# A four-layer gated network on one core: product-key queries ahead, gelus beside tiles, the rest weight behind the next scores, dispatch weights on GpSimd

**Profile.** The page is one execution under the profiler, slowest core; times in us unless marked ns, Lnnn a source line. Parts: engine busy times, 40 slices in busy tenths (PEclk is TensorE's granted clock), DMA queues, the critical chain, the costliest instruction groups (busy, mean ns, idle before and its releaser), DMA issues.

```text
span 2243.3 us, 39062 instructions
## 1 busy us (share of the span) xinstructions
PE 2040.8 (91%) x15561; PEld 1519.5 (68%) x15561; DVE 1248.2 (56%) x2725; ACT 738.0 (33%) x1481; POOL 509.6 (23%) x742
## 2 busy tenths in 40 slices
PE   7998799979999999978986999979999999998787
PEld 3555688835579999955542566768867767774687
DVE  4664122269963222238659888677714545554586
ACT  3432111134321111234423443222234333422563
POOL 3322200066525000037413223200000000000365
PEclk9998899989989999989998999989999999998799
DMA  3003677511034599912001111863100000000000
GB/s 99 2 2 138 242 287 287 186 53 47 20 114 147 211 332 333 327 43 90 11 20 57 75 57 76 301 262 111 59 1 1 1 1 1 1 20 1 3 16 22
DMA packets 64183, 227.37 MB, mean 101 GB/s; under 512 B 13826, under 2 KB 38914, under 8 KB 49027
## 3 DMA queue, kind: packets, MB, share of 16 engines
q1 hardware_dynamic: 59396, 212.29, 26.5%
q0 software_dynamic: 4608, 12.59, 1.7%
HBM read 183.43 MB, written 41.42 MB: 100 GB/s over the span
## 4 chain that ended last, share of the span: by engine, by line
PE 76%; DVE 13%; issue 5%; ACT 3%; POOL 2%; DMA 1%; SPq 0%; DVEq 0%; POOLq 0%; ACTq 0%
PE bank L1285 15%; PE bank L1299 7%; PE bank L917 6%; PE bank L1886 5%; PE bank L1827 5%; PE bank L464 4%; PE bank L487 3%; PE bank L138 3%; PE bank L424 3%; PE bank L975 3%; PE bank L985 3%; PE bank L910 3%; PE bank L460 2%; PE bank L498 2%; PE bank L2282 2%
## 5 line engine op out<-in xcount | busy, mean ns | idle before, releaser
L1285 PE MATMUL bank<-block_T,expert_w 128*128 128x128 f32 (+1 forms) x2352 | 279.5, 277 | 1.6 <-issue 1.6
L1285 PEld LDWEIGHTS bank<-block_T,expert_w 128*128 128x128 f32 (+1 forms) x2352 | 271.0, 188 | 14.0 <-issue 9.3
L1489 DVE TENSOR_TENSOR hidden<-silu,bank 128x256 f32<-128x256 f32 x202 | 78.5, 390 | 283.7 <-ACT silu L1376 283.7
L155 POOL TENSOR_SCALAR ln_var_eps<-ln_mean_var 128x1 f32<-128x1 f32 x128 | 30.8, 241 | 775.4 <-DVE ln_mean_var L150 775.1
L1376 ACT ACTIVATE silu<-bank 128x256 f32<-128x256 f32 x202 | 72.5, 359 | 403.1 <-PE bank L1285 401.7
L1299 PE MATMUL bank<-expert_w,hidden 128*128 128x256 f32 (+1 forms) x588 | 141.6, 383 | 0.0
L627 DVE TENSOR_REDUCE row_max<-bank 128x4 bf16<-128x512 f32 x192 | 122.7, 680 | 10.4 <-PE bank L446 10.0
L1774 PE MATMUL bank<-phiT,x_normed_T 128*128 128x512 f32 x256 | 123.2, 627 | 0.0
L1827 PE MATMUL bank<-x_normed,dispatch 128*128 128x256 f32 x512 | 118.5, 387 | 3.0 <-DVE dispatch L1978 3.0
L1087 DVE RECIPROCAL recips<-bank 128x512 f32<-128x512 f32 x32 | 107.4, 3358 | 21.8 <-PE bank L975 21.8
L569 ACT ACTIVATE probsT<-bank 128x512 f32<-128x512 f32 x128 | 69.5, 594 | 150.6 <-PE bank L464 149.8
(11 more groups left out here) (298 smaller groups left out, 4130.8 us busy)
## 6 DMA issues: line engine op xcount, KB each, us to landing
expert_w<-in_L_experts SPq DMA_DIRECT2D x39, 1536.0 KB, 9.0
expert_w<-in_L_experts SPq DMA_DIRECT2D x23, 2176.0 KB, 8.9
combine_exp_rows<-slot_logits SPq DMA_DIRECT2D x16, 1024.0 KB, 3.9
expert_w<-in_expert_w SPq DMA_DIRECT2D x11, 1024.0 KB, 8.0
dispatch<-combine_exp_rows SPq DMA_DIRECT2D x10, 1024.0 KB, 5.5
block_rows<-sorted_x SPq DMA_DIRECT2D x62, 128.0 KB, 8.7
sorted_y<-block_out SPq DMA_DIRECT2D x62, 128.0 KB, 8.9
slot_logits<-combine_exp_rows SPq DMA_DIRECT2D x6, 1024.0 KB, 4.8
```

The lines of the kernel that those rows point to most:

```text
L1285: mm = t.matmul(c.banks[o][0:m, at:at + P], w[:, col:col + m], x_in[:, k, :], start=k == 0, stop=k == KD - 1)
L1489: v.tensor_tensor(self.hid[s % 2][0:m, gr[0]:gr[0] + len(gr), :], self.silu[number % 2][0:m, 0:size].rearrange("p (c t) -> p c t", t=P), c ...
```

**Timings so far.**

| what | value |
|---|---|
| median of 3 runs (lowest, highest) | 2244.4 us (2243.78, 2249.95) |
| the profiled execution: time, span in the profile | 2244.59 us, 2243.3 us |
| busy share PE, PEld, DVE, ACT, POOL | 91%, 68%, 56%, 33%, 23% |
| chain that ended last | PE 76%, DVE 13%, issue 5%, ACT 3%, POOL 2% |
| TensorE's granted clock, whole span | 0.954 of 2.4 GHz |

**Reference program.**

```python
# soft mixture: 64 experts, 32 slots each
logits = (jnp.einsum('tzd,ed->tze', x, phi_w) + phi_b).reshape(t, z, n, p)
D = jax.nn.softmax(logits, axis=3)
C = jax.nn.softmax(logits, axis=2)
X_tilde = jnp.einsum('tznp,tzd->npd', D, x)
...
Y = jnp.einsum('tznp,npH->tzH', C, Y_tilde)

# last attention
E = jnp.einsum('bhqd,bhkd->bhqk', Q, K)
E = jnp.where(key_padding_mask[:, None, None, :], -jnp.inf, E)
A = jax.nn.softmax(E / jnp.sqrt(jnp.float32(KEY_SIZE)), axis=-1)
Yp = jnp.einsum('bhqk,bhkd->bhqd', A, V)

# product-key mixture: 8 heads, two sets of 32 keys, the best 4 of each
q = (hidden_states @ Wq + bq).reshape(B, S, H, QD)
mean = q.mean(axis=(0, 1, 2))
var = q.var(axis=(0, 1, 2))
q = (q - mean) / jnp.sqrt(var + EPS_BN) * bn_gamma + bn_beta
q0 = _l2norm(q[..., :HALF])
q1 = _l2norm(q[..., HALF:])
s0 = jnp.einsum('bshq,kq->bshk', q0, k0)
s1 = jnp.einsum('bshq,kq->bshk', q1, k1)
ts0, ti0 = jax.lax.top_k(s0, DTK)
ts1, ti1 = jax.lax.top_k(s1, DTK)
...
eh = jax.nn.gelu(eh, approximate=False)
out = jnp.einsum('bshko,bshk->bso', up, eh * w)
```

**Patch.** Four parts, which don't depend on each other.

1. Soft mixture: `dve_dispatch` keeps the sum and the reciprocal, written to one of two tiles `one_over_expert_sum`; GpSimd multiplies the whole tile of 2048 columns after its subtraction, as soon as both halves' reciprocals are there. VectorE waits, before it sums tile b, that GpSimd has finished tile b-2.
2. Of the 16 query products 12 (those of the first 1536 tokens) are made in units 30 to 36 of the wide attention, in the banks of `turn`: 1, 1, 2, 2, 3, 2 and 1 of them, ahead of the output projection in even units. ScalarE copies them there, VectorE takes their statistics in units 34 and 36. The queries of two groups lie at the high end of SBUF, which the attention leaves free.
3. Of the eight gelus two are made ahead of the tiles and six in tiles 2, 3, 6, 7, 10 and 11, on TensorE between the output and the turned expert weights, on ScalarE at the end of the tile, behind the squares.
4. The rest weight of tile b-1 is summed behind the score multiply of tile b.

```diff
@@ WideAttention.pe, unit u (act and dve alike, with ahead_act and ahead_dve)
             for x in self.behind[u]:
                 self.pe_project(x)
+            self.ahead.ahead_pe(u)
             if u >= 4 and u % 2 == 0 and u // 2 - 2 < B:
                 self.pe_out_project(u // 2 - 2)
@@ Soft.dve_dispatch
         v.wait_ge(*self.disp_exped.at(4 * b + 2 * h + 2))
+        if b >= 2 and h == 0:
+            v.wait_ge(*self.disp_made.at(b - 1))
         v.tensor_reduce(sums, part, AX.X, ALU.add).then_inc(*c.vstep.up())
         v.wait_ge(*c.vstep.now())
-        v.reciprocal(sums, sums).then_inc(*c.vstep.up())
-        v.wait_ge(*c.vstep.now())
-        v.tensor_tensor(part, part, sums[:, :, None].to_broadcast([P, n, PSLOT]), ALU.mult).then_inc(*(self.disp_made if h else c.vstep).up())
+        v.reciprocal(self.ginv[b % 2][:, h * n:(h + 1) * n], sums).then_inc(*self.inverted.up())
@@ Soft.pool
             g.tensor_tensor(m, m, spread(self.smax), ALU.subtract).then_inc(*self.less_slot.up())
+            g.wait_ge(*self.inverted.at(2 * b + 2))
+            m = by_expert(self.disp[b % self.nd])
+            g.tensor_tensor(m, m, self.ginv[b % 2][:, :, None].to_broadcast([P, NEXP, PSLOT]), ALU.mult).then_inc(*self.disp_made.up())
@@ Peer
+        self.early = {30: (0,), 31: (1,), 32: (2, 3), 33: (4, 5), 34: (6, 7, 8), 35: (9, 10), 36: (11,)}
+        self.early_stats = {34: range(0, 6), 36: range(6, 12)}
...
+    def ahead_pe(self, u):
+        if u == 30:
+            self.c.nc.tensor.wait_ge(*self.loaded.at(12))
+        for n in self.early.get(u, ()):
+            self.pe_query(n, self.c.turn(("peer", "query", n)))
...
+    def gelus_beside(self, b):
+
+        return (2 * (b // 4) + b % 4,) if b % 4 >= 2 and b < B - 4 else ()
@@ Peer.pe
-        for n in range(3):
+        for n in range(2):
             self.pe_gelu(n)
...
-        for n in range(3, 8):
-            self.pe_gelu(n)
...
             if b >= 3:
                 self.pe_out(b - 3)
+            for n in self.gelus_beside(b):
+                self.pe_gelu(n)
             if 1 <= b <= B:
                 self.pe_experts(b - 1)
@@ Peer.act
-        for n in range(8):
+        for n in range(2):
             self.act_gelu(n)
...
             if b + 2 < B:
                 self.act_queries(b + 2)
+            for n in self.gelus_beside(b):
+                self.act_gelu(n)
@@ Peer.dve_choice
                         self.inv[b % 2][:, :, None].to_broadcast([P, NG, NKEY]), ALU.mult).then_inc(*self.s_kept.up())
+        if b >= 1:
+            self.dve_rest(b - 1)
         v.wait_ge(*self.s_kept.at(b + 1))
@@ Peer.dve_experts
-        if b == 0:
-            v.wait_ge(*self.gelu_kept.at(8))
+        if b % 4 == 0:
+            v.wait_ge(*self.gelu_kept.at(b // 2 + 2))
@@ Peer.dve
+            if b == B:
+                self.dve_rest(B - 1)
...
-            if b < B:
-                self.dve_rest(b)
```

More of the change, by code:

```diff
@@ L1066, in act @@
                 self.act_project(x)
+            self.ahead.ahead_act(u)
     def dve_max(self, u):
@@ L1121, in dve @@
                 self.dve_normalize(u - 2)
+            self.ahead.ahead_dve(u)
             if u >= 4 and u % 2 == 0 and u // 2 - 2 < B:
@@ L1729, in begin @@
         self.gmax, self.gsum = t("expert_max", [P, NEXP], BF16), t("expert_sum", [P, NEXP])
+        self.ginv = [t("one_over_expert_sum", [P, NEXP]) for _ in range(2)]
         self.smax, self.ssum = t("slot_max", [P, PSLOT]), t("slot_sum", [P, PSLOT])
@@ L2171, in __init__, with ahead_act, ahead_dve @@
         self.keys = t("keys", [P, 32])
+        self.qst = t("q_stats", [P, self.QT, 4, 6])
+        self.q = [t("queries_T", [P, self.QT, 512])]
         self.weights_end = c.at
         assert c.at - c.floor <= 3 * KD * HEADS * QD * 4
+        self.q += [c.high("queries_T", [P, self.QT, 512]) for _ in range(2)]
+        self.low = c.limit
         self.loaded = c.named("peer_weights", 16)
-    def ahead_dve(self):
-        pass
+        self.q_made, self.q_kept, self.q_stat = c.named("peer_queries"), c.named("peer_queries_kept"), c.named("query_stats")
+        self.early = {30: (0,), 31: (1,), 32: (2, 3), 33: (4, 5), 34: (6, 7, 8), 35: (9, 10), 36: (11,)}
+        self.early_stats = {34: range(0, 6), 36: range(6, 12)}
+        self.q_bank = {}
+    def ahead_pe(self, u):
[3 more added lines that the diff above has]
+            self.pe_query(n, self.c.turn(("peer", "query", n)))
+    def ahead_act(self, u):
+        if u == 30:
+            self.c.nc.scalar.wait_ge(*self.loaded.at(12))
+        for n in self.early.get(u, ()):
+            self.act_query(n)
+    def ahead_dve(self, u):
+        for n in self.early_stats.get(u, ()):
+            self.dve_query_stat(n)
     def ahead_sp(self):
@@ L2298, in pe @@
         self.misc_n = 0
-        t.wait_ge(*self.loaded.at(12))
-        for g in range(4):
-            t.wait_ge(*c.of_tile(c.xnT_ready, self.s, 4 * g + 3))
-            for m in range(QT):
-                n = g * QT + m
-                c.take(n % 4)
-                for k in range(KD):
-                    mm = t.matmul(c.banks[n % 4], self.wq[:, k, m * P:(m + 1) * P], c.xnT[:, k, g * 512:(g + 1) * 512],
-                                  start=k == 0, stop=k == KD - 1)
-                mm.then_inc(*self.q_made.up())
-                c.freed[n % 4] = self.q_kept.at(n + 1)
+        for n in range(3 * QT, 4 * QT):
+            c.take(n % 4)
+            self.pe_query(n, n % 4)
         bank = self.misc("keys")
@@ L2612, in program @@
     peer = Peer(c)
-    last = WideAttention(c, 3, soft, peer, SBUF_END)
+    last = WideAttention(c, 3, soft, peer, peer.low)
     soft.behind = peer.front = last
```

48 lines of the change are left out of this document (28 added, 20 removed).

**Outcome.** Change in run time: -2.6%.

| what | before | after |
|---|---|---|
| median (lowest, highest) of 4 runs, us | 2245.15 (2243.78, 2249.95) | 2186.41 (2185.82, 2192.16) |
| ratio of the times, 95% interval | | 0.9739 [0.9727, 0.975] |
| the profiled execution: time, span, us | 2244.59, 2243.3 | 2185.82, 2184.6 |
| granted clock, whole span | 0.954 | 0.965 |
| chain that ended last | PE 76%, DVE 13%, ACT 3% | PE 81%, DVE 9%, ACT 4% |

The account below looks back on a forecast made before the run. TensorE was taken as busy nearly everywhere, with VectorE setting the first four soft-mixture steps. 21.4 + 20.5 + 4.7 = 46.6 us off 2244.6 gave 2198.0, and 1 for the clock 2197 us; range 2184 to 2212, its own 2188 to 2202.

Parts of the forecast that it names:

- freed steps of the soft mixture: First four soft-mixture steps: without the two multiplies, VectorE takes 9.65 us a step from 15.05, 21.6 us less.
- The attention's end: Wide attention's last units to first product-key scores: early queries and fewer gelus ahead bring 20.5 us less.
- four new waits: TensorE, attention's end to first scores: new waits of 0.8, 0.9, 0.4 and 3.0 us come back.
- the 1 us for the lower clock: Attention's end: products at the lower clock after the 2.54 us wait, up to 1.5 us, taken as 1.
- The first rival: Product-key tiles: gelus are on TensorE's path, 15 intervals get 3 us longer, 2205.7 us; chance 0.18.
- The second rival: Soft mixture: VectorE's reductions stall behind GpSimd's second operation, 4.5 us return to each step, 2217.8 us; chance 0.05.
- the soft mixture's term: Dispatch multiplies moved to GpSimd: 21.6 - 3.0 + 4.8 - 2.0 = 21.4 us less; 26.4 with neither new wait.
- both new waits: Soft mixture: TensorE waits for GpSimd's multiply 3.0 us more before first slot sums, 2.0 more before the last.
- The sum's -4.7: Product-key tiles: rest weight and gelus together, 10.4 - 3.0 - 2.7 = 4.7 us less.
- The rest weight was to bring 7.4 us: Product-key tiles: VectorE's wait for key weights goes, 10.4 us, less 3.0 of longer waits for norms.
- the gelus to cost 2.7: Product-key tiles: gelus overfill TensorE's waits for GpSimd by some 0.9 us, counted three times.
- the slower rival: Product-key tiles: TensorE stays at the lower clock, 15 intervals take 76 us more, 2279 us; chance 0.01.

Follow-up runs that it names:

- before_with_products: Kernel before the change, plus six unread products of a gelu product's shape on TensorE in tiles 2, 3, 6, 7, 10 and 11: 2242.50 us, ratio 0.9985.
- rest_with_products: Kernel before the change, with the rest weight behind the next score multiply and an unread 256-column product in tiles 2 to 14: 2233.51 us, ratio 0.9944.
- gelus_in_waits: Changed kernel, two gelus moved ahead of the first scores, four in tiles 2, 5, 8, 11, short unread products in other tiles from 3 to 14: 2182.38 us.
- waits_filled: gelus_in_waits plus four unread products in TensorE's waits of the first two tiles, and the last tile's dispatch multiply on VectorE: 2179.57 us, ratio 0.9705.
- subtract_form: Changed kernel, GpSimd's subtraction taking a constant operand spread along each expert's 32 slots instead of the slot maxima: 2187.34 us in one run.

**Why the prediction was right in direction and too small in size.**

**Right.** VectorE's multiply did wait for GpSimd's subtraction, and freed steps of the soft mixture are bounded as computed (9.65 forecast, 9.27 measured). The attention's end went by its terms: four new waits of 5.6 us where 5.1 were forecast, and 21.5 us less, as forecast with the 1 us for the lower clock after the old waits. The first rival's place is half true: an interval with a gelu is bounded by TensorE, at 7.94 us, but that is shorter than the 8.34 before. The second rival (reductions that stall beside GpSimd) is refuted by the 1.2 us of 32 reductions. The Trainium skill (Perfetto Trace Analysis, Optimizing Scalar/DVE Operations) says that a move between these two engines might not help, as they share a read port. Here it brought 31 us: 20 of them a change of order on VectorE brings as well, and the reductions that stayed on VectorE beside GpSimd didn't stall.

**First step that failed: the size of the soft mixture's term** (-21.4, its best end -26.4, measured -30.3 up to unit 30). GpSimd's multiply was priced by the subtraction of the same size, 4.5 us; it costs 3.64, because of the way in which the operand is spread. The trace of the kernel before had a nearer row, GpSimd's multiply for the expert weight parts: the same size, and one of its operands spread in that way, each value over 32 columns in a row (groups of GpSimd):

```profile
L2563 POOL TENSOR_TENSOR xpert_weight_parts<-key_weights 128x2048 f32<-128x2048 f32 x16 | 58.2, 3635 | 1.3
```

The price made both new waits too long, by 1.5 us together. The rest was missing from the sum. The first four steps went from 15.10 to 9.25 us on the mean, where 15.05 to 9.65 was forecast, which is 1.8 us in all. The first step with slot sums, 17.24 us before and 14.71 after, held two waits of 1.00 and 1.26 us and was counted like the others: 2.1 us. Each of the ten others lost 0.61 us and not 0.44, since a wait costs more than its row says: where nothing is waited for, the next product begins 0.17 us ahead of the modelled end of the one before (1272.67 us against 1270.96 + 1.88 after). The last sums take 12.29 us from 13.53 (granted clock 0.86 from 0.78). These come to 8.3 of the 8.9 us. I had read one step and multiplied it.

**Second step that failed: the tiles.** The sum's -4.7 is near the measured -6.5 by luck, as two errors cancel. The rest weight was to bring 7.4 us and the gelus to cost 2.7. Alone, the rest weight brings 3.8 us and the gelus shorten the tiles by 5.4. The prediction had the clock, with 6.74 and 3.81 us for the same 32 products, and used it only against the slower rival; it should have been a term: work put into TensorE's waits raises the granted clock, and so shortens the products that VectorE's norms wait for. The experiments before_with_products and rest_with_products show this with products that nobody reads.

**Not settled.** What is left of the third interval. Where the first turned weights run at a low clock it is long: 11.14 us behind 6.74 (clock 0.54, rest_with_products), 10.06 behind 5.66 (0.66, gelus_in_waits). With the clock at 1.00 they take 3.73 us and it still takes 9.19 (waits_filled). There VectorE waits 1.72 us for norms, which TensorE makes behind these weights; and the weights begin at 2057.93, behind an added product, though GpSimd's parts end at 2056.42. That points at the product, but no run leaves it out. Nor is it settled which of the parts overlap in the tiles.

**What to carry to other kernels.**

Where a two-input VectorE operation takes three times its length beside GpSimd, first try another place for it in VectorE's own order; here the move to another engine was the smaller part. Price an operation by a row with the same kind of operands and the same size, wherever in the trace it lies, and add up every step of a stage, its first and last above all. Before a wait of TensorE is accepted as harmless, compare the same product's duration after it and elsewhere: where it differs, put useful work into the wait, no longer than the wait is, and count the clock as a term of its own.

**What the runs showed of the hardware.**

- Here a TensorE that did more finished sooner: six unread products in the tiles brought the kernel from 2245.39 to 2242.50 us, and 13 short ones, 0.59 us each, on top of the fourth part 2242.42 to 2233.51 us (ratios to the kernel before 0.9986 and 0.9944), with the granted clock in the tiles from 0.93 to 1.00.
- GpSimd's two-input operation on 128x2048 float32 takes 4.53 us where its small operand's 32 values repeat as a whole and 3.64 us where each value is repeated 32 times in a row (subtract_form); VectorE, undisturbed, takes 2.29 us for the multiply.
